# The merge pass: normalising by a scalar-tensor-tensor instruction with a repeated column instead of a tensor-scalar instruction

## The chip, the cores and the metric

The kernel runs on 1 core of one Trainium2 chip. The metric is the device time of one execution in microseconds (us). The kernel before takes 2075.54 us in the median of 3 runs (2075.48 to 2077.41).

## The reference

One layer of a gated cross-attention block works on x of 4 batches of 1024 tokens with 512 features, all in float32:

```
x = x + tanh(g_xattn) * attention(layernorm(x), ctx, ctx)     # 16 heads of 32, w_q, w_k, w_v, w_o with biases
x = x + tanh(g_ffn)  * ffn(layernorm(x))                      # 512 -> 2048 -> 512
layernorm(x) = (x - mean(x)) / sqrt(var(x) + 1e-5)            # over the 512 features of a token
ffn: h = x @ w1 + b1, rounded to multiples of 1/256; a piecewise-linear GELU of 33 points, rounded;
     h @ w2 + b2, rounded
```

The change touches the second layernorm, the one between attention and the feed-forward part.

## The kernel before

The program has three passes. The front pass projects q, k and v and computes attention (to about 1305 us of the span). The merge pass (function `merge_pass`, about 1308 to 1448 us) multiplies the attention output by w_o, adds it to x, normalises, and transposes the result. The feed pass does the feed-forward part (from 1451 us). The passes hand over through arrays in device memory.

TensorE multiplies float32 values as sums of three products of rounded high parts and low remainders. So operands are split: ScalarE copies the high part (`o_high`, L1032, and for the feed-forward weights L1063), and VectorE or GpSimd subtracts it to get the low part (`o_low`, L1079, on VectorE; L1018 on GpSimd).

The merge pass goes over 16 chunks of 256 tokens. A chunk has two tiles of 128 tokens on the 128 partitions by 512 features. Each engine has its own program, written out by hand, and runs it in order; semaphores join them. For chunk n:

- TensorE (PE): `transposes` of chunk n-1 (8 matmuls, L1151), then `project` of chunk n+1 (24 matmuls, L1136).
- VectorE (DVE): x2 = gate * product + x for both tiles (L1092, from PSUM), the statistics (L1097), a copy (L1099) and the aggregation (L1101), then `o_low` of chunk n+2 (L1079), which waits for ScalarE's `o_high` of n+2, then the normalisation of both tiles (L1110), which waits for GpSimd's reciprocal deviation `rstd`, for the earlier transposes and for the earlier squares.
- ScalarE (ACT): the sums of squares of the normalised tiles of chunk n-1 (L1054), `turned` (L1042, the transposed result from PSUM to SBUF), `o_high` of n+2 (L1032), and the high part of a share of the feed-forward weights (L1063).
- GpSimd (POOL): var + eps (L1012) and the power -0.5 (L1014) of chunk n, the bias added to both x tiles of chunk n+1 (L1006, twice), and the low part of the weight share (L1018).
- SyncE (SP): loads of the attention output, of x and of the weight share, and stores of x2 and of the transposed result; 512 KB each, five of them for a chunk.

The order on each engine is fixed by these programs; there is no planner. Buffers of `xn`, `mv` and `rstd` are single, so chunk n+1 cannot be normalised before TensorE and ScalarE have read chunk n.

In the feed pass, lines that serve as measures of the same kinds of instruction are L1375 (GpSimd, a subtraction with two SBUF sources, 128x512), L1396 and L1437 (VectorE, tensor-scalar, SBUF to SBUF, 128x512), and L1444 (VectorE, scalar-tensor-tensor with a scalar per partition and two sources in SBUF, 128x512).

Of the kernel before, what the change touches and what calls it, by code (L numbers as in the profile page):

```python
# [25 lines left out]
ALU = mybir.AluOpType  # L26
# [3 lines left out]
P = 128  # L30
BATCH, SEQ, D = 4, 1024, 512
# [37 lines left out]
def words(ap):  # L69

    return ap.bitcast(F32)
# [777 lines left out]
def merge_pass(nc, wf_hi, wf_lo, norms, x, oT, woT, bo, g_x, wff, x2_out, xnT):  # L849
# [12 lines left out]
    with ExitStack() as ctx:  # L862
# [12 lines left out]
        x2 = m.sb("x2", [P, 2, TT, D])  # L875
        xn = m.sb("xn", [P, TT, D])
# [3 lines left out]
        mv = m.sb("mv", [P, TT, 2])  # L880
        rstd = m.sb("rstd", [P, 2, TT])
# [25 lines left out]
        xn_done = m.sem("xn_done")  # L907
# [16 lines left out]
        def steps(engine, step):  # L924
            for s in range(2):
                step(0, s)
            with engine.Fori(0, LOOPS) as i:
                for s in range(2, BODY + 2):
                    step(i, s)
            for s in range(2, NCH - BODY * LOOPS + 1):  # L930
                step(LOOPS, s)

        def exists(i, s):
            return not isinstance(i, int) or 0 <= BODY * i + s < NCH

        def started(i, s):

            return not isinstance(i, int) or BODY * i + s >= 2
# [135 lines left out]
        @block.vector  # L1074
        def _(dve):
            def o_low(i, s):
                if exists(i, s):
                    dve.wait_ge(o_hi_done, BODY * i + s + 1)
                    nc.vector.tensor_tensor(o_lo[:, s % 2], ot[:, s % 2], words(o_hi[:, s % 2]),  # L1079
                                            ALU.subtract).then_inc(o_lo_done, 1)  # L1080

            def step(i, s):
                if not exists(i, s):
                    return
                n, par = BODY * i + s, s % 2

                dve.wait_ge(xb_done, TT * n + TT)
                if started(i, s):
                    dve.wait_ge(x2_stored[par], DMA * (BODY // 2 * i + s // 2))
                for t in range(TT):  # L1090
                    dve.wait_ge(po_done, TT * n + t + 1)
                    nc.vector.scalar_tensor_tensor(out=x2[:, par, t], in0=po[par][t][:], scalar=gate_t[:], in1=xt[:, par, t],  # L1092
                                                   op0=ALU.mult, op1=ALU.add).then_inc(x2_done, 1)

                for t in range(TT):
                    dve.wait_ge(x2_done, TT * n + t + 1)
                    nc.vector.bn_stats(stats[:, t], x2[:, par, t]).then_inc(stats_done, 1)  # L1097
                dve.wait_ge(stats_done, TT * n + TT)
                nc.vector.tensor_copy(carry[:], stats[:, 0, 0:1])  # L1099
                for t in range(TT):  # L1100
                    nc.vector.bn_aggr(mv[:, t], stats[:, t]).then_inc(aggr_done, 1)  # L1101
                o_low(i, s + 2)

                if not isinstance(i, int) or n >= 1:
                    dve.wait_ge(tp_done, TB * n)
                    dve.wait_ge(norm_done, TT * n)
                dve.wait_ge(aggr_done, TT * n + TT)
                dve.wait_ge(rstd_done, 2 * n + 2)
                for t in range(TT):
                    nc.vector.tensor_scalar(xn[:, t], x2[:, par, t], mv[:, t, 0:1], rstd[:, 1, t:t + 1],  # L1110
                                            ALU.subtract, ALU.mult).then_inc(xn_done, 1)

            o_low(0, 0)
            for k in range(KD):
                dve.wait_ge(wo_hi_done, k + 1)
                nc.vector.tensor_tensor(wo_lo[:, k], wo_raw[:, k], words(wo_hi[:, k]), ALU.subtract).then_inc(wo_lo_done, 1)
            dve.wait_ge(gate_done, 1)
            nc.vector.tensor_scalar(bo_all[:], bo_all[:], gate_t[:], None, ALU.mult).then_inc(bias_done, 1)
            o_low(0, 1)
            steps(dve, step)  # L1120

        @block.tensor
# [509 lines left out]
```

## Time and profile before

| | |
|---|---|
| median of 3 runs | 2075.54 us |
| the profiled execution | 2075.48 us |
| its span, first to last instruction | 2073.7 us |
| busy in the span: PE, DVE, ACT, POOL | 1986.0, 1559.7, 1059.5, 976.0 us |
| mean granted clock of TensorE | 0.984 |
| stretch of the merge pass | about 1308 to 1448 us |

The profile lists, for every instruction, its engine, its line, the tile it writes and the tiles it reads (`mrg_xn<-mrg_x,mrg_mv,mrg_rstd`), start and duration. A duration runs from the moment the instruction is released to its end, so it holds any time for which the instruction stands in the engine without moving data. "Idle before" is time in which the engine had nothing in hand, with what ended it.

### The profile page before, as it was taken

What the parts mean: (1) busy time and instruction counts of PE and PEld (TensorE: products, weight loads), DVE (VectorE), ACT (ScalarE), POOL (GpSimd) and SP (SyncE); (2) the same over time, 40 slices, a digit from 0 to 9 for tenths busy, and PEclk for the clock granted to TensorE, in tenths of its full rate; (3) what the DMA queues carried; (4) which work ended last, traced back from release to release, by engine and by line L of the source; (5) the groups of instructions that cost most, each with busy time, mean ns of one, the idle gap of its engine ahead of it and who ended that gap; (6) DMA issues with size and microseconds to landing.
All of it is one profiled execution on the core that took longest, in us unless ns stands there. A gap on an engine that the chain in (4) does not pass through costs nothing. (4 is left out here: it accounts for less than half of the span.)

```text
span 2073.7 us, 31961 instructions
## 1 busy us (share of the span) xinstructions
PE 1986.0 (96%) x10594; PEld 1251.4 (60%) x10594; DVE 1559.7 (75%) x2595; ACT 1059.5 (51%) x1398; POOL 976.0 (47%) x405
## 2 busy tenths in 40 slices
PE   7999999999999999999999999687899999999997
PEld 6888874444444444444444444465688888888886
DVE  6455657787767787777877875587779888888876
ACT  3232225555545555455555556355656556557554
POOL 1000007566656666566666667587234334334332
PEclk9999999999999999999999999899899999999999
DMA  6749367033303333123333000797101101101110
GB/s 248 262 163 317 139 200 157 7 83 83 78 24 66 83 83 80 37 56 78 83 82 78 12 12 12 237 339 270 67 1 62 61 0 61 61 3 57 62 41 22
DMA packets 117718, 200.20 MB, mean 97 GB/s; under 512 B 7632, under 2 KB 41424, under 8 KB 117584
## 3 DMA queue, kind: packets, MB, share of 16 engines
q1 hardware_dynamic: 117584, 198.48, 33.2%
q8 instruction: 76, 1.25, 0.3%
q14 instruction: 58, 0.48, 0.1%
HBM read 122.43 MB, written 75.50 MB: 95 GB/s over the span
## 5 line engine op out<-in xcount | busy, mean ns | idle before, releaser
L200 DVE TENSOR_REDUCE att_mx<-att_sm 128x1 f32<-128x512 f32 x1024 | 670.9, 675 | 206.4 <-PE att_sm L189 206.1
L660 POOL TENSOR_TENSOR att_psum<-att_probs 128x2048 f32<-128x2048 f32 x127 | 582.2, 4584 | 404.4 <-PE att_den L811 351.5
L696 ACT ACTIVATE att_probs<-att_st 128x1024 f32<-128x1024 f32 x512 | 497.4, 1022 | 428.0 <-PE att_st L770 367.2
L189 PE MATMUL att_sm<-att_ks,att_qs 96*128 96x512 f32 x1024 | 453.0, 449 | 5.7 <-DVE att_mx L200 5.4
L1375 POOL TENSOR_TENSOR ffn_a<-ffn_a,ffn_v 128x512 f32<-128x512 f32 x128 | 219.9, 1718 | 385.0 <-DVE ffn_v L1396 385.0
L189 PEld LDWEIGHTS att_sm<-att_ks,att_qs 96*128 96x128 f32 x1024 | 190.0, 188 | 343.1 <-DVE att_mx L200 221.1
L770 PE MATMUL att_st<-att_qs,att_ks 98*128 98x512 f32 x1024 | 324.5, 400 | 6.8 <-issue 4.5
L786 PE MATMUL att_o<-att_probs,att_vg 128*32 128x512 f32 x2048 | 276.6, 612 | 0.1
L770 PEld LDWEIGHTS att_st<-att_qs,att_ks 98*128 98x128 f32 x1024 | 194.8, 191 | 45.0 <-issue 11.0
L1318 ACT ACTIVATE ffn_g<-ffn_v,ffn_lower_bias 128x512 f32<-128x512 f32 x128 | 93.1, 728 | 233.9 <-DVE ffn_v L1396 233.9
L1529 PE MATMUL ffn_h<-ffn_x_hi,wf_hi 128*128 128x512 f32 x512 | 205.2, 401 | 4.3 <-DVE ffn_x_lo L1450 4.3
L1545 PE MATMUL ffn_acc<-wf_lo,ffn_y 128*128 128x512 f32 x512 | 203.1, 397 | 0.0
L1545 PE MATMUL ffn_acc<-wf_hi,ffn_y 128*128 128x512 f32 x512 | 202.4, 395 | 0.0
L1529 PE MATMUL ffn_h<-ffn_x_lo,wf_hi 128*128 128x512 f32 x512 | 202.3, 395 | 0.0
L1529 PE MATMUL ffn_h<-ffn_x_hi,wf_lo 128*128 128x512 f32 x512 | 201.7, 394 | 0.0
L811 PE MATMUL att_den<-att_psum,att_ones 128*32 128x256 f32 x2032 | 162.4, 392 | 0.0
L732 DVE RECIPROCAL att_den<-att_den 128x64 f32<-128x64 f32 x256 | 136.2, 538 | 27.3 <-ACT att_den L706 22.3
L1406 DVE TENSOR_TENSOR ffn_g<-ffn_g 128x512 f32<-128x512 f32 x128 | 104.9, 819 | 64.7 <-ACT ffn_g L1319 64.7
L378 POOL TENSOR_TENSOR prj_rstd<-prj_mv,prj_eps_half 128x4 f32<-128x4 f32 x8 | 1.6, 201 | 246.4 <-DVE prj_mv L454 246.4
L1529 PEld LDWEIGHTS ffn_h<-ffn_x_hi,wf_hi 128*128 128x128 f32 x512 | 97.2, 190 | 27.0 <-DVE ffn_x_lo L1450 4.4
L1529 PEld LDWEIGHTS ffn_h<-ffn_x_lo,wf_hi 128*128 128x128 f32 x512 | 96.7, 189 | 24.9
L1529 PEld LDWEIGHTS ffn_h<-ffn_x_hi,wf_lo 128*128 128x128 f32 x512 | 96.7, 189 | 22.6
(135 smaller groups left out, 2699.2 us busy)
## 6 DMA issues: line engine op xcount, KB each, us to landing
att_qs<-q_hi SPq DMA_DIRECT2D x64, 256.0 KB, 9.9
att_ks<-k_hi SPq DMA_DIRECT2D x32, 512.0 KB, 9.8
prj_ct<-in_ctxT SPq DMA_DIRECT2D x8, 1024.0 KB, 9.6
prj_xt<-in_x SPq DMA_DIRECT2D x8, 1024.0 KB, 11.8
k_hi<-prj_kh SPq DMA_DIRECT2D x8, 1024.0 KB, 5.0
k_lo<-prj_kl SPq DMA_DIRECT2D x8, 1024.0 KB, 7.1
v<-prj_vt SPq DMA_DIRECT2D x8, 1024.0 KB, 4.4
att_qs<-q_lo SPq DMA_DIRECT2D x32, 256.0 KB, 8.3
```

The lines of the kernel that those rows point to most:

```text
L189: nc.tensor.matmul(self.sm_ps[n % 2][:], self.qs[g][0:STACK, half, j, st * P:(st + 1) * P], self.ks[g][0:STACK, j, th * NT:(th + 1) * NT], ...
L200: nc.vector.tensor_reduce(self.mx2[h % 2][:, i // SB, i % SB:i % SB + 1], self.sm_ps[n % 2][:], AX_X, ALU.max).then_inc(self.sm_read, 1)
L660: nc.gpsimd.tensor_tensor(psum[q % 2][:], probs[:, slot], probs[:, slot + 1], ALU.add).then_inc(sum_done, 1)
L696: nc.scalar.activation(probs[:, s % PS, 2 * p:2 * p + 2], st_ps[p][:], ACT.Exp, scale=SCALE).then_inc(exp_done, 1)
L732: ins = nc.vector.reciprocal(den[h % 2][:, e * E8:(e + 1) * E8], den[h % 2][:, e * E8:(e + 1) * E8])
L770: mm = nc.tensor.matmul(st_ps[p][:, j % 2], ks[g][0:MROWS, j, kt * P:(kt + 1) * P], qs[g][0:MROWS, half, j], start=True, stop=True)
L786: mm = nc.tensor.matmul(o_ps[j * DH:(j + 1) * DH], vg[g][:, kt, j * DH:(j + 1) * DH], probs[:, s % PS, j], start=(kt == 0), stop=(kt == KT ...
L811: mm = nc.tensor.matmul(den_ps[j * DH:(j + 1) * DH, cols], ones[:], psum[q % 2][:, j, cols], start=first and part == 0, stop=last and part ...
L1375: nc.gpsimd.tensor_tensor(a[:, b], a[:, b], v[:, b], ALU.subtract).then_inc(f_done, 1)
L1406: nc.vector.tensor_tensor(g1[:, b], g1[:, b], g0[:, b], ALU.subtract).then_inc(d_done, 1)
L1529: mm = nc.tensor.matmul(h_ps[s % HB][:], lhsT, rhs, start=(j == 0), stop=(j == len(products) - 1))
L1545: mm = nc.tensor.matmul(acc[t][:], lhsT, rhs, start=(f == 0 and j == 0), stop=(f == KF - 1 and j == len(products) - 1))
```

## The change

Both tiles of a chunk are normalised in one instruction each, before and after: (x2 - mean) * rstd. Before, it is a `tensor_scalar`: one tensor source (x2) and two scalars per partition (mean and rstd). After, it is a `scalar_tensor_tensor`: x2 is the first tensor source, the mean is the scalar, and rstd, a column of one element per partition, is read as a second tensor source of 512 elements with a step of zero. Source, destination, type, semaphores and their values stay the same.

```diff
                 for t in range(TT):
-                    nc.vector.tensor_scalar(xn[:, t], x2[:, par, t], mv[:, t, 0:1], rstd[:, 1, t:t + 1],
-                                            ALU.subtract, ALU.mult).then_inc(xn_done, 1)
+                    nc.vector.scalar_tensor_tensor(out=xn[:, t], in0=x2[:, par, t], scalar=mv[:, t, 0:1],
+                                                   in1=rstd[:, 1, t:t + 1].broadcast_to([P, D]),
+                                                   op0=ALU.subtract, op1=ALU.mult).then_inc(xn_done, 1)
```

On VectorE, in the unrolled end of the merge pass (`mrg_` names its tiles), the difference of the two programs reads:

```order
 L1101 BN_AGGR mrg_mv<-mrg_stats 128x2 x2
 L1079 TENSOR_TENSOR mrg_o_lo<-mrg_ot,mrg_o_hi 128x1024
-L1110 TENSOR_SCALAR mrg_xn<-mrg_x,mrg_mv,mrg_rstd 128x512 x2
+L1110 SCALAR_TENSOR_TENSOR mrg_xn<-mrg_x,mrg_mv,mrg_rstd 128x512 x2
 L1092 SCALAR_TENSOR_TENSOR mrg_x<-mrg_po,mrg_gate_t,mrg_xt 128x512 x2
 L1097 BN_STATS mrg_stats<-mrg_x 128x6 x2
```

Nothing moves: the two instructions stand where they stood, and the other engines have the same instructions in the same order.

## Rows read from the trace of the kernel before

**Rows 1.** The page's head, its slices and the chain that ended last.
```profile
span 2073.7 us, 31961 instructions
PE   7999999999999999999999999687899999999997
PE 29%; DVE 0%; DMA 0%; SPq 0%; issue 0%; ACT 0%; DVEq 0%
```

**Rows 2.** Busy time by engine, granted clock, DMA share and rate in one stretch.
```profile
core 0: us, PE busy (x) PEld busy (x) DVE busy (x) ACT busy (x) POOL busy (x), PEclk, DMA share, GB/s
1343.00:1420.00 77.00, 66.82 (x321) 52.57 (x320) 69.06 (x101) 43.46 (x81) 69.32 (x51) 1.00 1.00 341
```

**Rows 3.** Waits in 1343 to 1421 us: us in total, times, longest.
```profile
ACT mrg_squares L1054 <- DVE mrg_xn L1110: 31.4, 10, 3.3
PE mrg_tp L1151 <- DVE mrg_xn L1110: 10.2, 10, 1.1
DVE mrg_o_lo L1079 <- ACT mrg_o_hi L1032: 8.3, 11, 0.8
```

**Rows 4.** Timeline of one chunk, VectorE: start, duration (us), line, operation.
```profile
1391.40 1.50 DVE L1110 TENSOR_SCALAR mrg_xn<-mrg_x,mrg_mv,mrg_rstd 128x512 f32<-128x512 f32 x1
1392.82 1.40 DVE L1092 SCALAR_TENSOR_TENSOR mrg_x<-mrg_po,mrg_gate_t,mrg_xt 128x512 f32<-128x512 f32 x2
...
1395.51 0.24 DVE L1101 BATCH_NORM_AGGREGATE mrg_mv<-mrg_stats 128x2 f32<-128x6 f32 x2
1396.54 1.23 DVE L1079 TENSOR_TENSOR mrg_o_lo<-mrg_ot,mrg_o_hi 128x1024 fp32r<-128x1024 f32 x1 [0.79 <-ACT mrg_o_hi L1032]
1397.68 2.94 DVE L1110 TENSOR_SCALAR mrg_xn<-mrg_x,mrg_mv,mrg_rstd 128x512 f32<-128x512 f32 x2
```

**Rows 5.** The same chunk on ScalarE.
```profile
1393.02 0.63 ACT L1054 ACTIVATE mrg_squares<-mrg_xn 128x512 bf16<-128x512 f32 x1 [3.29 <-DVE mrg_xn L1110]
...
1395.45 1.06 ACT L1032 ACTIVATE mrg_o_hi<-mrg_ot 128x1024 fp32r<-128x1024 f32 x1
```

**Rows 6.** The same chunk on GpSimd.
```profile
1391.15 1.46 POOL L1006 TENSOR_TENSOR mrg_xt<-mrg_xt,mrg_bo_all 128x512 f32<-128x512 f32 x1
1392.58 2.57 POOL L1018 TENSOR_TENSOR wf_lo<-mrg_raw,wf_hi 128x1024 f32 x1
1395.83 0.20 POOL L1012 TENSOR_TENSOR mrg_rstd<-mrg_mv,mrg_consts_t 128x2 f32<-128x2 f32 x1 [0.68 <-DVE mrg_mv L1101]
...
1396.79 3.55 POOL L1006 TENSOR_TENSOR mrg_xt<-mrg_xt,mrg_bo_all 128x512 f32<-128x512 f32 x2
```

**Rows 7.** Lines over the whole run: ns min/median/max, first and last start.
```profile
L1110 DVE TENSOR_SCALAR mrg_xn<-mrg_x,mrg_mv,mrg_rstd x32: 534/1498/2457, 1328.5 to 1444.5; 128x512 f32<-128x512 f32 x32
L1006 POOL TENSOR_TENSOR mrg_xt<-mrg_xt,mrg_bo_all x32: 1283/1460/2137, 1318.2 to 1436.3; 128x512 f32<-128x512 f32 x32
L1396 DVE TENSOR_SCALAR ffn_v<-ffn_a x128: 410/417/427, 1468.3 to 2054.1; 128x512 int32<-128x512 int32 x128
```

**Rows 8.** L1110 and L1006, the first instruction of a pair (one instruction each).
```profile
L1110 DVE TENSOR_SCALAR mrg_xn<-mrg_x,mrg_mv,mrg_rstd x1: 1522/1522/1522, 1390.0 to 1390.0; 128x512 f32<-128x512 f32 x1
L1006 POOL TENSOR_TENSOR mrg_xt<-mrg_xt,mrg_bo_all x1: 2101/2101/2101, 1389.1 to 1389.1; 128x512 f32<-128x512 f32 x1
```

**Rows 9.** L1444 and L1375 in the feed pass, alone and beside each other.
```profile
L1444 DVE SCALAR_TENSOR_TENSOR ffn_x<-ffn_x_raw,ffn_gate_t,ffn_x x2: 742/742/743, 1557.7 to 1558.3; 128x512 f32<-128x512 f32 x2
L1444 DVE SCALAR_TENSOR_TENSOR ffn_x<-ffn_x_raw,ffn_gate_t,ffn_x x2: 739/1268/1796, 1562.4 to 1564.2; 128x512 f32<-128x512 f32 x2
1561.34 2.35 POOL L1375 TENSOR_TENSOR ffn_a<-ffn_a,ffn_v 128x512 f32<-128x512 f32 x1 [4.22 <-DVE ffn_v L1396]
1561.78 0.76 DVE L1437 TENSOR_SCALAR ffn_x_raw<-ffn_x_raw 128x512 f32<-128x512 f32 x2
1562.45 2.46 DVE L1444 SCALAR_TENSOR_TENSOR ffn_x<-ffn_x_raw,ffn_gate_t,ffn_x 128x512 f32<-128x512 f32 x2
```

**Rows 10.** The last chunk's pair: VectorE, and GpSimd beside it.
```profile
1442.08 2.91 DVE L1110 TENSOR_SCALAR mrg_xn<-mrg_x,mrg_mv,mrg_rstd 128x512 f32<-128x512 f32 x2 [1.20 <-POOL mrg_rstd L1014]
1441.92 2.34 POOL L1018 TENSOR_TENSOR wf_lo<-mrg_raw,wf_hi 128x1024 fp32r<-128x1024 f32 x1
```

## The prediction

> **What bounds the kernel now.** I read the page first. The span is 2073.7 us and TensorE is busy nine tenths or more in nearly all of its slices of 52 us; the dip in slices 26 to 29 (1296 to 1503 us) is the merge pass and what lies at its two ends [rows 1]. The chain that ended last begins only in the feed pass, so it says nothing of the stage that is changed; but the feed pass cannot start before the merge pass has stored, so a microsecond more or less on the merge pass's own loop is one in the total.
>
> Then I took a steady stretch of the merge pass. In 1343 to 1420 us VectorE is busy 69.06 of 77 us, GpSimd 69.32, TensorE 66.82, and the DMA engines are at a share of 1.00 [rows 2]. No engine is plainly the bound, so the loop has to be found in the waits: ScalarE's squares wait 31.4 us for the normalised tile in 10 chunks, TensorE's transposes wait 10.2 us for the same tile, and VectorE's `o_low` waits 8.3 us for ScalarE's `o_high` [rows 3]. Nothing of size waits for a DMA.
>
> That is a closed loop of two engines. Followed through one chunk: the normalisation pair ends at 1391.40 + 1.50 = 1392.90 [rows 4]; ScalarE starts the squares at 1393.02, and behind them come the transposed result and `o_high`, which ends at 1395.45 + 1.06 = 1396.51 [rows 5]; `o_low` starts at 1396.54, the next pair at 1397.68, and that ends at 1397.68 + 2.94 = 1400.62 [rows 4]. So one turn is 3.61 (ScalarE) + 1.17 (`o_low`, up to the start of the pair) + 2.94 (the pair) = 7.72 us, and the pair is on it with its full length. VectorE's other work (L1092 to L1101) lies beside ScalarE's part and ends at 1395.75, 0.79 us before `o_low` can start. GpSimd's rstd is ready at about 1396.8, 0.9 us before the pair needs it [rows 6].
>
> **Why the pair takes 2.94 us.** A tensor-scalar instruction of this size from SBUF to SBUF takes 417 ns where GpSimd is idle (128 of them), and L1110 itself 534 at its shortest, but 1498 in the median [rows 7]. The rest is standing still. The first of the pair starts at 1389.96 and ends 1.52 later, at 1391.48; GpSimd's first bias addition runs from 1389.10 for 2.10, to 1391.20 (one turn of 7.72 before the start at 1397.68) [rows 4, 8]. So it ends 0.28 us behind GpSimd's instruction. GpSimd's second addition, from 1391.15 for 1.46 instead of the 1.283 of an undisturbed one, ends at 1392.61, and the second of the pair ends 0.29 behind that, at 1392.90 [rows 4, 6, 7]. The two engines take turns: VectorE, GpSimd's first, VectorE's first, GpSimd's second, VectorE's second. Each tensor-scalar holds the turn only about 1.46 - 1.28 = 0.18 us beyond GpSimd's own start.
>
> **The change, part by part.** It removes 32 tensor-scalar instructions and adds 32 scalar-tensor-tensor ones at the same places with the same waits. No wait, DMA, buffer or other instruction moves. What changes is how long each works, and whether it still takes turns with GpSimd.
>
> *Whether.* L1444 is the same kind of instruction: one scalar per partition, two sources in SBUF, 128x512. Alone it takes 742 ns; where GpSimd's L1375 is under way it takes 1796 [rows 9]. L1375 ends at 1561.34 + 2.35 = 1563.69, L1444 at 1562.45 + 1.80 = 1564.24, 0.55 us behind it. So such an instruction stands behind GpSimd just as L1110 does now, and the new form keeps the turns. The one difference is that its second source is a column with step zero, which no row shows; I take it as a source like another.
>
> *How long.* Behind a GpSimd instruction the old form ends 0.28 us after it and the new kind 0.55 [rows 8, 9]: +0.27 for the first of the pair. GpSimd's second addition starts its work after the first of the pair has read, so it too comes 0.27 later; the second of the pair ends behind that, again 0.55 instead of 0.28. The pair ends 0.27 + 0.27 = 0.54 us later, and grows from 2.94 to 3.48. The bounds for this term: if GpSimd doesn't have to wait for the new form, only the last 0.27 counts; if the first of the pair holds GpSimd off to its very end, 0.55 behind GpSimd's first addition, where now the hold is 0.18, GpSimd's second comes 0.37 later, and the pair 0.37 + 0.27 = 0.64; a column that is read more slowly than a full tensor would add without a bound that the rows give, and I take none of it, since 742 ns for 512 elements with full sources is the nearest row.
>
> *What lies beside it.* Nothing hides it. Seen from the pair's end, all that follows (squares, `o_high`, `o_low`, L1092 to L1101, rstd) keeps its distance, so its slacks of 0.79 and 0.9 us neither shrink nor help. GpSimd's weight share, 2.57 us behind the second addition, starts later with the pair and ends at the same distance before rstd is wanted: the 0.68 us that L1012 waits stay [rows 6]. TensorE's wait before the transposes grows from 1.1 to about 1.6. DMA gets more time for the same bytes.
>
> *The sum.* 15 of the 16 chunks have this pair behind GpSimd's additions: 15 x 0.54 = 8.1. In the last there are no more additions: the first of its pair stands behind the weight share, which ends at 1441.92 + 2.34 = 1444.26 (+0.27), and the second takes 534 ns alone [rows 7, 10], in the new form 742 (+0.21): 0.48. Together 8.6 us. The loop of one chunk hangs on that of the one before through all 16, the last without `o_low` too, where the pair waits for rstd. The profiled execution took 2075.48 us, 1.8 more than its span and 0.06 less than the median: 2075.48 + 8.6 = 2084.1 us.
>
> **A rule weighed against the rows.** The Trainium skill, "SBUF — State Buffer", section "Who interferes with whom", says that a VectorE instruction with two SBUF inputs contends with a GpSimd instruction that reads SBUF, and that the second to issue is blocked until the first has finished. If I take "finished" at its word, GpSimd's second addition would start work only at the end of the first of the pair, 0.28 behind GpSimd's first in the old form; it has a wait of 0.18, so it starts before that end. By the page's wording the new form would cost the upper of the two bounds, 0.64 for the pair and 15 x 0.64 + 0.48 = 10 us in all; by the value that I take, 8.6.
>
> **The rivals.**
>
> *A. VectorE keeps the turn between the two of the pair (faster).* GpSimd's L1375 was released at 1561.34, yet two L1437 released at 1561.78 and later ran undisturbed, 0.76 for both, and only then GpSimd worked [rows 9]. So the engine that waits longer does not always come next. If the second of the new pair went right behind the first, it would not stand behind GpSimd's second addition: the pair would be 1.20 (behind GpSimd's first) + 0.52 + 0.74 = 2.46 us, 0.48 less than now, and 15 x 0.48 = 7 us less in all: 2068.3. It decides where the new form leaves less room between two of them than the old. Against it: all of the 30 L1110 in front of which an addition stood waited for it (median 1498), and behind two L1437 the L1444, which also fetches a scalar first, lost its turn. The page named above has whoever issues first win, which speaks against A; the L1437 rows differ from it.
>
> *B. No turns any more (faster).* If the zero-step column doesn't count as a second source, the pair would run undisturbed, 2 x 0.74 less the overlap, about 1.4 us, 1.54 less. TensorE then stops it: 66.82 of 77 us busy is 6.69 us of each 7.71 [rows 2], so at most 1.0 us a chunk is won, 14 to 15 us: about 2061. The DMA share of 1.00 speaks for less. The Trainium skill, "Perfetto Trace Analysis", section "Optimizing Scalar/DVE Operations", names only two-port instructions as holders of the port shared with GpSimd, and "VectorE: DVE Perf Modes" says that a two-source float32 instruction is none; by these two B would hold. L1444 at 1796 ns speaks against it.
>
> *C. GpSimd isn't held off.* Only the last 0.27 of each pair counts: 15 x 0.27 + 0.48 = 4.5, 2080.0.
>
> *D. Nothing measurable.* The pair's length is swallowed somewhere, for instance since the loop isn't closed as I read it, or A in some chunks and the forecast in others. 2075.5.
>
> *E. TensorE's clock.* The granted clock is 1.00 in the stretch with a wait of 1.1 us in every chunk [rows 2, 3]. Should it fall to the lower of its two levels, 1.2 GHz, with waits of 1.6, TensorE's 6.69 us would be twice that and the pass up to 80 us longer. Nothing in these rows shows it near.
>
> **How the numbers follow.** This kernel's measurement can tell 0.2%, 4.2 us, from no change. Forecast 0.70; C 0.07; A 0.09; B 0.05; D 0.07; E 0.02. C is at the border of slower and same, and I count 0.05 of it as slower: slower 0.77, same 0.09, faster 0.14. The range leaves out A, B, E and most of D, and holds C's upper part and the forecast with its bounds of 0.45 to 0.75 a chunk: 2079 to 2088.
>
> **What the profile of the changed kernel would show.** L1110 as a scalar-tensor-tensor with a median near 1.77 us (now 1498), and 742 for the last; a pair of 3.48 us in the timeline; L1006 with its second of a pair at about 1.73 instead of 1.46; a chunk every 8.25 us instead of 7.72; the wait of the transposes at 1.6 us; the wait of `o_low` for `o_high` unchanged at 0.8 and that of L1012 at 0.7; the merge pass 8.6 us longer, both others unchanged. A second of the pair near 740 ns would show A; a median of 740 for all, and a chunk of under 7 us, B; an L1006 that stays at 1.46, C. The forecast is wrong if the column with step zero takes a turn of another length than a full source, or none.

## The result

The changed kernel takes 2083.31 us in the median of 7 runs (2081.51 to 2088.25), the kernel before 2077.84 in 7 runs (2075.48 to 2080.49), the three given before the change among them; the ratio is 1.0029, with a 95% interval of 1.0017 to 1.0041. Timed once more in 5 runs against 9, it was 1.0042 (1.0028 to 1.0056). So the change makes the kernel slower by 0.3 to 0.4%: the medians differ by 5.5 us the first time and by 8.8 the second.

The profiled execution of the changed kernel is its slowest, 2088.25 us with a span of 2086.5. That is 12.8 us above the span before, more than the timed difference. Where the spans part has to be read by stage. The normalisation line of the changed kernel over the whole run, with those of GpSimd's additions and weight share (ns min/median/max, first and last start):

```profile
L1110 DVE SCALAR_TENSOR_TENSOR mrg_xn<-mrg_x,mrg_mv,mrg_rstd x32: 740/1754/2727, 1333.0 to 1457.0; 128x512 f32<-128x512 f32 x32
L1006 POOL TENSOR_TENSOR mrg_xt<-mrg_xt,mrg_bo_all x32: 1278/1718/2135, 1321.7 to 1448.0; 128x512 f32<-128x512 f32 x32
L1018 POOL TENSOR_TENSOR wf_lo<-mrg_raw,wf_hi x16: 2340/2840/2854, 1335.8 to 1454.2; 128x1024 f32 x10, 128x1024 fp32r<-128x1024 f32 x6
```

Against [rows 7]: L1110 from 1498 to 1754 ns in the median, L1006 from 1460 to 1718. The first pair starts at 1333.0 instead of 1328.5, 4.5 us later, before the change has done anything; the last pair starts its second instruction at 1457.0 and ends at 1457.7, against 1442.08 + 2.91 = 1444.99 before [rows 10]. From the first start to the last end the pairs take 124.7 us instead of 116.5: 8.3 us more. From there to the end of the span both kernels take 628.7 us. So 8.3 of the 12.8 us lie in the merge pass and 4.5 in the front pass.

One chunk of the changed kernel on VectorE (start, duration in us, line, operation, idle before it):

```profile
1398.56 3.46 DVE L1110 SCALAR_TENSOR_TENSOR mrg_xn<-mrg_x,mrg_mv,mrg_rstd 128x512 f32<-128x512 f32 x2
1401.94 1.40 DVE L1092 SCALAR_TENSOR_TENSOR mrg_x<-mrg_po,mrg_gate_t,mrg_xt 128x512 f32<-128x512 f32 x2
...
1405.65 1.23 DVE L1079 TENSOR_TENSOR mrg_o_lo<-mrg_ot,mrg_o_hi 128x1024 fp32r<-128x1024 f32 x1 [0.78 <-ACT mrg_o_hi L1032]
1406.80 3.45 DVE L1110 SCALAR_TENSOR_TENSOR mrg_xn<-mrg_x,mrg_mv,mrg_rstd 128x512 f32<-128x512 f32 x2
```

The pair takes 3.46 us instead of 2.94 [rows 4], and the next starts 8.24 us later instead of 7.72. The idle time before `o_low` is 0.78, as before. The same chunk on GpSimd:

```profile
1397.68 3.78 POOL L1006 TENSOR_TENSOR mrg_xt<-mrg_xt,mrg_bo_all 128x512 f32<-128x512 f32 x2
1401.43 2.84 POOL L1018 TENSOR_TENSOR wf_lo<-mrg_raw,wf_hi 128x1024 f32 x1
1404.95 0.20 POOL L1012 TENSOR_TENSOR mrg_rstd<-mrg_mv,mrg_consts_t 128x2 f32<-128x2 f32 x1 [0.68 <-DVE mrg_mv L1101]
```

The two additions together grow from 3.55 to 3.78 us and the weight share from 2.57 to 2.84 [rows 6]. The first addition, which runs ahead of the pair, keeps its 2.1 us; the second (1.46, now 1.72) and the share stand 0.26 to 0.27 us longer behind an instruction of the pair. In all 15 chunks that have additions, both of the pair end 0.28 to 0.29 us behind the GpSimd addition that they waited for before the change, and 0.55 behind it after. The waits in 1343 to 1421 us (total, times, longest):

```profile
ACT mrg_squares L1054 <- DVE mrg_xn L1110: 38.0, 10, 3.8
PE mrg_tp L1152 <- DVE mrg_xn L1110: 15.2, 10, 1.6
...
DVE mrg_o_lo L1079 <- ACT mrg_o_hi L1032: 7.0, 9, 0.8
POOL mrg_rstd L1012 <- DVE mrg_mv L1101: 6.2, 9, 0.7
```

TensorE waits for the normalised tile 0.5 us more in each chunk than in [rows 3], and ScalarE's longest wait grows by 0.5; the two waits that should keep their length do.

### The profile page after: what moved, and what is told of

Same layout as the page of the kernel before. It is cut to its first block and busy times, and to the rows that moved or that the text cites. A ratio compares the mean times of both kernels' runs of the same rounds, so it can differ in the third digit from the quotient of the medians.

```text
span 2086.5 us, 31961 instructions
## 1 busy us (share of the span) xinstructions
PE 1990.7 (95%) x10594; PEld 1254.8 (60%) x10594; DVE 1568.7 (75%) x2595; ACT 1058.2 (51%) x1398; POOL 983.1 (47%) x405
## 5 line engine op out<-in xcount | busy, mean ns | idle before, releaser
L1530 PEld LDWEIGHTS ffn_h<-ffn_x_hi,wf_hi 128*128 128x128 f32 x512 | 97.1, 190 | 27.4 <-DVE ffn_x_lo L1451 4.8
L1546 PEld LDWEIGHTS ffn_acc<-wf_lo,ffn_y 128*128 128x128 f32 x512 | 96.2, 188 | 23.5
```

Of the source, the lines that this page charges most:

```text
L1530: mm = nc.tensor.matmul(h_ps[s % HB][:], lhsT, rhs, start=(j == 0), stop=(j == len(products) - 1))
L1546: mm = nc.tensor.matmul(acc[t][:], lhsT, rhs, start=(f == 0 and j == 0), stop=(f == KF - 1 and j == len(products) - 1))
```

## The experiments

The theory: the pair and GpSimd's instructions take turns, and the new form lengthens each turn by 0.26 us. What each run decides is in its expectation. "Merge stretch" is the time from the start of the first normalisation to the end of the last.

### The changed kernel again

> The changed kernel once more, timed. Turns theory (the pair L1111/L1110 takes turns with GpSimd's additions and grows from 2.94 to 3.46 us): the merge pass, from the start of its first pair to the end of its last, is 8.3 us longer than in the kernel before, and the median time is 6 to 9 us above the kernel before. Rival (part of the 12.8 us between the two profiled spans belongs to the change outside the merge pass, in the front pass, where the first pair starts 4.5 us later): the front pass is again 4 to 5 us longer than that of the kernel before, and the median 10 to 13 us above.

The pair took 3.46 us, the chunk 8.23, and the merge stretch 124.7 us, 8.3 above the kernel before. The median was 2084.16 against 2075.39, 8.8 us more, at the upper end of the theory's 6 to 9. The first pair started at 1331.5: 2.9 us late, where the first profile of the changed kernel had it 4.5 late. In the twelve profiles of this study, whose front pass is the same code, it starts anywhere from 1325.4 (`noadd_ts`) to 1335.0 (`vec_add_stt`), and at 1328.5, as in the kernel before, in one with the new form in it (`first_only`). What differs between them is how long TensorE's granted clock was at the lower of its two levels before 1295 us: 17 us in the three that start first (1325.4 to 1327.9), 20 to 24 in the next four (1328.5 to 1330.0), 27 in four more (1331.5 to 1334.3), 31 in the one that starts last. The stretch 820 to 880 us of `noadd_ts`, then of `vec_add_stt` (PE, PEld, DVE, ACT, POOL busy, granted clock, DMA share, GB/s):

```profile
820.00:880.00 60.00, 55.54 (x340) 24.64 (x338) 43.19 (x77) 29.00 (x33) 34.50 (x9) 0.97 0.20 45
820.00:880.00 60.00, 55.59 (x318) 24.86 (x318) 41.34 (x73) 27.35 (x30) 33.95 (x9) 0.91 0.15 34
```

The single profiles alone don't clear the change of it: the four with only the old form start at 1325.4 to 1328.5, the eight with the new one at 1328.5 to 1335.0, and why is not shown. The timed medians do, since they leave no room for it: new and old form differ by 5.5 and 8.8 us here, where the merge stretch differs by 8.3, and in the two pairs of runs timed further down by 6.3 and 0.8, where it differs by 6.6 and 0.7. The rival wanted a median 10 to 13 us above, and falls.

### Only one of the two tiles

```diff
                 for t in range(TT):
-                    nc.vector.tensor_scalar(...)
+                    if t == 0:          # second_only: t == 1
+                        nc.vector.scalar_tensor_tensor(...)
+                    else:
+                        nc.vector.tensor_scalar(...)
```

> Only the first tile of each pair is normalised by the new form. Turns theory: the first ends 0.54 us behind GpSimd's first addition, GpSimd's second addition takes 1.72 us instead of 1.46, the second of the pair keeps its 1.50; the pair takes 3.20 us and a steady chunk 7.98. Rival (the new form's own length is all that counts, GpSimd isn't held off by it): the second addition stays at 1.46, the pair at 2.94 and the chunk at 7.72.

> Only the second tile of each pair is normalised by the new form. Turns theory: GpSimd's second addition stays at 1.46 us, the second of the pair takes 1.76, the pair 3.20 and a steady chunk 7.98; GpSimd's weight share, which stands behind it, takes 2.84 us instead of 2.57. Rival (GpSimd isn't held off): the same pair, but the share stays at 2.57. With the run before, the two halves should add up to the 0.52 of both.

One chunk of `first_only` on VectorE, and the GpSimd instructions beside it:

```profile
1392.08 1.78 DVE L1111 SCALAR_TENSOR_TENSOR mrg_xn<-mrg_x,mrg_mv,mrg_rstd 128x512 f32<-128x512 f32 x1
1393.78 1.49 DVE L1115 TENSOR_SCALAR mrg_xn<-mrg_x,mrg_mv,mrg_rstd 128x512 f32<-128x512 f32 x1
...
1391.22 3.76 POOL L1006 TENSOR_TENSOR mrg_xt<-mrg_xt,mrg_bo_all 128x512 f32<-128x512 f32 x2
1394.95 2.57 POOL L1018 TENSOR_TENSOR wf_lo<-mrg_raw,wf_hi 128x1024 f32 x1
```

And of `second_only`:

```profile
1393.51 1.51 DVE L1115 TENSOR_SCALAR mrg_xn<-mrg_x,mrg_mv,mrg_rstd 128x512 f32<-128x512 f32 x1
1394.94 1.76 DVE L1111 SCALAR_TENSOR_TENSOR mrg_xn<-mrg_x,mrg_mv,mrg_rstd 128x512 f32<-128x512 f32 x1
...
1392.63 3.52 POOL L1006 TENSOR_TENSOR mrg_xt<-mrg_xt,mrg_bo_all 128x512 f32<-128x512 f32 x2
```

In the first, the second instruction of the pair is the old form with its old 1.49 us, and yet the pair takes 3.19: the 0.26 went through GpSimd, whose additions grew to 3.76 while its weight share stayed at 2.57. In the second, the additions keep 3.52, and the weight share behind the new form grows to 2.84 us. Both pairs take 3.19, both chunks 7.97, and the merge stretches 120.7 and 120.6 us: 4.2 and 4.1 above the kernel before, together the 8.3 of both. The rival of a GpSimd that isn't held off falls: it wanted 2.94 in `first_only`.

### A full tensor in place of the column

```diff
-                                                   in1=rstd[:, 1, t:t + 1].broadcast_to([P, D]),
+                                                   in1=bo_all[:],
```

> The new form with a full tensor of 512 elements (the bias) as second source instead of the column of step zero; so it doesn't multiply by the reciprocal deviation. Turns theory: the step makes no difference, the pair takes 3.46 us and a steady chunk 8.24, both within 0.03. Rival (the repeated column is read more slowly, or takes the turn for longer, than a full source): a pair that is shorter by 0.1 us or more.

The pair took 3.46 us, the chunk 8.24, the merge stretch 125.0 (124.7 with the column). Here a column with a step of zero holds its turn as long as a full tensor does, and counts as a second tensor source.

### No GpSimd instruction beside the pair

```diff
-    nc.gpsimd.tensor_tensor(xt[:, s % 2, t], xt[:, s % 2, t], bo_all[:], ALU.add).then_inc(xb_done, 1)
+    nc.gpsimd.tensor_tensor(xt[:, s % 2, t, 0:1], xt[:, s % 2, t, 0:1], bo_all[:, 0:1], ALU.add).then_inc(xb_done, 1)
...
                 if exists(i, s):
+                    pool.wait_ge(xn_done, TT * n + TT)
                     pool.wait_ge(share_hi, n + 1)
```

> The old form (tensor-scalar), and no GpSimd instruction beside the pair: the additions of the bias are cut to one column of 512 (so 511 columns are left without the bias) and the weight share waits until the pair is done. Turns theory: the pair takes about 0.9 us (2 x 534 less their overlap) instead of 2.94; the loop over ScalarE then takes 3.61 + 1.17 + 0.9 = 5.7, TensorE's 6.7 us take over, and a steady chunk takes 6.7 to 7.0. Rival (the 2.94 us have another cause, such as the two scalars per partition): the pair stays above 2 us.

> The same with the new form (511 columns of the bias left out, the weight share behind the pair). Turns theory: the pair takes 1.40 us (2 x 742 less their overlap), 0.5 more than the old form here, but the ScalarE loop is 6.2 and still under TensorE's 6.7, so that a chunk takes the same 6.7 to 7.0 as with the old form and the merge pass is within 2 us of it. Rival (the new form costs the loop its length wherever it stands): the chunk is 0.5 us longer than with the old form, the merge pass 8.

The normalisation lines of `noadd_ts` and `noadd_stt` over the run, and each one's stretch 1343 to 1400 us (PE, PEld, DVE, ACT, POOL busy, granted clock, DMA share, GB/s):

```profile
L1111 DVE TENSOR_SCALAR mrg_xn<-mrg_x,mrg_mv,mrg_rstd x32: 530/546/556, 1325.4 to 1421.4; 128x512 f32<-128x512 f32 x32
1343.00:1400.00 57.00, 57.00 (x284) 47.02 (x283) 44.72 (x87) 37.56 (x71) 38.07 (x44) 1.00 1.06 400
```
```profile
L1111 DVE SCALAR_TENSOR_TENSOR mrg_xn<-mrg_x,mrg_mv,mrg_rstd x32: 744/747/751, 1334.3 to 1431.0; 128x512 f32<-128x512 f32 x32
1343.00:1400.00 57.00, 57.00 (x281) 46.78 (x280) 47.11 (x89) 37.05 (x69) 43.38 (x45) 1.00 1.06 397
```

No instruction of 32 stands behind GpSimd any more: 546 and 747 ns in the median, pairs of 1.01 and 1.41 us. (GpSimd's additions of one column still stand behind VectorE, up to 1.2 us where the shortest take 0.2, but nothing on the loop waits for them.) TensorE is busy in all 57 us, a chunk takes 6.5 us in both, a little under the 6.7 to 7.0 that I expected, and the merge stretches are 96.5 and 97.4 us. So about 20 us of the merge pass go together with the turns, until TensorE is the limit. And the new form, 0.4 us longer in each pair, costs 0.9 us here, where the pair takes no turns and TensorE sets the pace. (The times of 2052.76 and 2062.32 us differ for the front pass, where the first pair starts at 1325.4 and 1334.3.)

### GpSimd's program in another order

With the whole computation again: the additions of chunk n+1 stand ahead of rstd of chunk n, and the weight share behind a wait for the pair.

```diff
             def step(i, s):
                 n = BODY * i + s
+                add_bias(i, s + 1)
                 if exists(i, s):
                     pool.wait_ge(aggr_done, TT * n + TT)
...
-                add_bias(i, s + 1)
                 if exists(i, s):
+                    pool.wait_ge(xn_done, TT * n + TT)
                     pool.wait_ge(share_hi, n + 1)
```

> The whole computation with the old form, with GpSimd's program in another order: additions of chunk n+1, then rstd of n, then a wait for the pair of n, then the weight share of n. Turns theory: the pair stands alone and takes 0.9 us; GpSimd's additions now fall on the statistics and on o_low, which may wait for one of them, so a steady chunk takes 6.8 to 7.2 us instead of 7.72, the merge pass 8 to 14 us less, about 2064 in all. Rival (the gain is given back: o_low stands behind both additions, or the DMA engines, at a share of 1.00 before, allow no faster chunk): a chunk of 7.5 or more and no gain over 3 us.

> The same order of GpSimd's program with the new form. Turns theory: the pair takes 1.40 us; the price of the new form over the old one is at most its own 0.5 us a chunk (if the pair is still on the loop, 8 us in all) and nothing of it comes from GpSimd; 2064 to 2072. Rival: the new form costs the same 8 us as in the kernel's own order, whatever GpSimd does, by taking turns elsewhere.

`moved_ts` took 2079.94 us against 2075.14, ratio 1.0021 (1.0011 to 1.0030), and `moved_stt` 2086.20, ratio 1.0045 (1.0031 to 1.0059). The theory had said 2064 and 2064 to 2072: both missed by 14 us or more. There was no gain but a small loss, and the old form came out as its rival had it. One chunk of `moved_ts` on GpSimd, and VectorE beside it:

```profile
1378.31 2.39 POOL L1019 TENSOR_TENSOR wf_lo<-mrg_raw,wf_hi 128x1024 f32 x1 [1.42 <-DVE mrg_xn L1111]
1380.67 3.51 POOL L1006 TENSOR_TENSOR mrg_xt<-mrg_xt,mrg_bo_all 128x512 f32<-128x512 f32 x2
1384.41 0.71 POOL L1015 TENSOR_TENSOR mrg_rstd<-mrg_rstd,mrg_consts_t 128x2 f32<-128x2 f32 x1
...
1381.67 1.37 DVE L1080 TENSOR_TENSOR mrg_o_lo<-mrg_ot,mrg_o_hi 128x1024 fp32r<-128x1024 f32 x1 [0.78 <-ACT mrg_o_hi L1033]
1385.26 1.00 DVE L1111 TENSOR_SCALAR mrg_xn<-mrg_x,mrg_mv,mrg_rstd 128x512 f32<-128x512 f32 x2 [2.22 <-POOL mrg_rstd L1015]
```

The pair does take 1.00 us, near the theory's 0.9. But I had not put the loop over GpSimd together: weight share, both additions (one of them standing behind `o_low`, 3.51 instead of 2 x 1.28), rstd, then the pair, for which the weight share waits 1.42. It takes 8.23 us, and VectorE now waits 2.22 us for rstd. What the shorter pair gave was taken back by a new wait. Between the two forms the merge stretch differs by 126.2 - 119.6 = 6.6 us, 0.41 a chunk, which is their own difference of 1.41 - 1.00: on a loop, but without turns in the pair, only that counts. In `moved_stt` TensorE waited up to 2.1 us for the tile in a chunk, and its granted clock fell: the mean of 1343 to 1420 us is 0.91, with short stretches at the lower of its two levels, where all the other profiles have 1.00.

```profile
1343.00:1420.00 77.00, 64.38 (x280) 50.74 (x280) 49.70 (x91) 38.21 (x73) 59.86 (x45) 0.91 0.92 305
```

It cost nothing that shows, since the 6.6 us are accounted for without it; the loop over GpSimd set the pace, not TensorE.

### The additions on VectorE

```diff
+            def add_bias(i, s):
+                if exists(i, s):
+                    dve.wait_ge(x_in[s % 2], DMA * (BODY // 2 * i + s // 2 + 1))
+                    for t in range(TT):
+                        nc.vector.tensor_tensor(xt[:, s % 2, t], xt[:, s % 2, t], bo_all[:], ALU.add).then_inc(xb_done, 1)
...
                     nc.vector.bn_aggr(mv[:, t], stats[:, t]).then_inc(aggr_done, 1)
+                add_bias(i, s + 1)
                 o_low(i, s + 2)
...
                 if exists(i, s):
+                    pool.wait_ge(xn_done, TT * n + TT)
                     pool.wait_ge(share_hi, n + 1)
```

The first two parts stand in VectorE's program, the last in GpSimd's, from which the additions are taken out.

> The whole computation with the old form; the two additions of the bias (chunk n+1) move from GpSimd to VectorE, between the aggregation of chunk n and o_low, and GpSimd's weight share waits until the pair is done. Turns theory: VectorE takes no turns any more; its work in a chunk is 5.1 us (pair 1.0, L1092 1.4, statistics 1.3, aggregation 0.3, o_low 1.1) plus 1.25 for the additions, 6.4; the chunk takes 6.5 to 6.9 us, the merge pass 13 to 18 us less than in the kernel before, about 2060. Rival (the order matters, not the turns, as when GpSimd's program was reordered; VectorE becomes the bound): a chunk of 7.5 us or more, no gain.

> The same with the new form. Turns theory: the pair takes 1.40 us instead of 1.0, VectorE's work 6.8 us a chunk, so that VectorE is now near or at the bound: a chunk of 6.7 to 7.2, up to 0.4 us more than the old form in this order, 0 to 6 us in the median. Rival (the new form costs its 0.52 us a chunk and 8 us in all wherever it stands): 8 us above the old form in this order.

`vec_add_ts` took 2054.35 us against 2075.79, ratio 0.9901 (0.9884 to 0.9917); `vec_add_stt` 2055.17, ratio 0.9900 (0.9883 to 0.9916). Both beat the kernel before by about 21 us (the merge stretch by 19.4 and 18.7), more than the 13 to 18 that I had written down, with nothing of the computation left out. One chunk of `vec_add_ts` on VectorE, then a wait and the stretch 1343 to 1400 us:

```profile
1376.44 1.33 DVE L1077 TENSOR_TENSOR mrg_xt<-mrg_xt,mrg_bo_all 128x512 f32<-128x512 f32 x2
1377.70 1.22 DVE L1070 TENSOR_TENSOR mrg_o_lo<-mrg_ot,mrg_o_hi 128x1024 fp32r<-128x1024 f32 x1
1378.83 0.99 DVE L1108 TENSOR_SCALAR mrg_xn<-mrg_x,mrg_mv,mrg_rstd 128x512 f32<-128x512 f32 x2
1379.74 1.55 DVE L1089 SCALAR_TENSOR_TENSOR mrg_x<-mrg_po,mrg_gate_t,mrg_xt 128x512 f32<-128x512 f32 x2
...
ACT wf_hi L1054 <- DMA mrg_raw<-in_wff: 18.3, 9, 2.2
...
1343.00:1400.00 57.00, 57.00 (x280) 46.84 (x279) 54.50 (x108) 37.34 (x68) 32.70 (x28) 1.00 1.06 400
```

VectorE has no gap in these rows, though it took on 1.33 us of work a chunk; TensorE is busy throughout, and the largest wait is one for a load. A chunk takes 6.50 us and the merge stretch 97.1; in `vec_add_stt` 6.49 and 97.8, where I had expected a chunk of 6.7 to 7.2. The new form's price is 0.7 us in the merge stretch and 0.8 in the medians of 4 runs each, which this measurement can't tell from nothing. The rival's 8 us fall.

## Why the prediction was right

- The time, 2084.1, against a measured median of 2083.31 (and 2084.16 in the second session): the sign and the mechanism hold, and the size nearly. That the time came within 1 us is in part luck: I added 8.6 us to the profiled execution of 2075.48, the lowest of the seven runs, whose median is 2077.84. The measured difference is 5.5 us there, and 8.8 in the second session. The merge stretch, which doesn't have the front pass's scatter in it, is 8.3 us longer in both profiles of the changed kernel: 15 x 0.52 + 0.48, against 15 x 0.54 + 0.48 in the sum.
- The loop over ScalarE. Turn, chunk and slacks came as forecast: a chunk of 8.23 us (8.25 forecast), 0.78 us before `o_low`, 0.69 before L1012, 1.5 before the transposes (1.6).
- Turns. The pair takes 3.46 us (3.48): `first_only` and `second_only` show each +0.26 by itself, the first handed on through GpSimd, the second through the pair's end. The bounds of 0.45 to 0.75 us a chunk under "How the numbers follow" don't come out of the working, which has 0.27 and 0.64; the measured 0.52 lies in both.
- Step zero. The one thing that no row of before showed, taken as a source like another, is one, as `full_source` shows.
- The last chunk: 740 ns for its second instruction (742 forecast).
- Where it missed: "both others unchanged". The front pass of the profiled execution was 4.5 us longer, and I had no term for its scatter. The timed medians leave no room for such an effect of the change, as said above; why the single profiles with the new form start later is open.
- Where it missed in a rival: in B, I let the DMA share of 1.00 at 341 GB/s speak for less gain, and TensorE's 6.69 us a chunk be the floor. Without turns the DMA engines moved 400 GB/s, and the chunk took 6.50: busy time read beside waits was no floor. The turns were thus worth 19 to 20 us of the merge pass, where B's arithmetic allowed 14 to 15.

Of the rivals, A (VectorE goes twice) and B (no turns) would have needed pairs of 2.46 and 1.4 us; no pair behind an addition was under 3.36. C (GpSimd isn't held off) would have left L1006 at 1.46 for the second of a pair; it is 1.72. D would have needed an unchanged chunk. In E the clock would have dropped; it is 1.00 in this stretch, though TensorE waits 0.5 us more a chunk (E was nearer than "nothing in these rows" made it: `moved_stt` has 0.91):

```profile
1343.00:1420.00 77.00, 61.77 (x300) 48.66 (x300) 69.70 (x94) 40.12 (x76) 70.13 (x47) 1.00 0.97 324
```

The rule of the Trainium skill ("SBUF — State Buffer", "Who interferes with whom") that I weighed holds for who contends: an instruction with two SBUF inputs and a GpSimd one that reads SBUF took turns in every chunk. Its wording that the second waits until the first has finished would, by the prediction's estimate, have made the pair 0.64 us longer; measured are 0.52. In the trace GpSimd's second addition loses 1.72 - 1.28 = 0.44 us, while the first of the pair ends 0.55 us behind GpSimd's first addition; whether the turn passes before that end, or GpSimd's instruction gets under way while it waits, the rows don't separate. By the two pages that B rested on, the Trainium skill's "Perfetto Trace Analysis" ("Optimizing Scalar/DVE Operations"), which names a two-port instruction as the holder, and "VectorE: DVE Perf Modes", the new form would have taken no turns; the pair of 3.46 us against 1.41 without additions beside it decides against that.

Why two L1437 of the feed pass overtook a GpSimd instruction that had been released earlier [rows 9] was not tried, and stays open. They do so in 7 places of the kernel before; in 7 others an L1437 released 0.4 us behind L1375 stood behind it, for 1.53 us.

## What to carry to other kernels

Read a VectorE instruction's duration against the same instruction in a place where GpSimd is idle: of 1.50 us only 0.53 was work and the rest standing in turn, and the same turns were what GpSimd's 1.46 instead of 1.28 showed. When the two engines work beside each other on SBUF, even an instruction of VectorE that nobody there waits for counts with its length, since GpSimd hands it on to the next. Where they take no turns, a form costs only its own length, and that only if it is on the loop: the two forms compared here differed by 6.6 us with the pair on the loop (`moved`) and by under 1 us with TensorE as the limit (`noadd`, `vec_add`). And before an instruction is made cheaper or dearer, ask whether its neighbour on GpSimd need be there at all: moving the additions onto VectorE, 1.3 us a chunk for an engine that was busy in 69 of 77 us, made the kernel 1% faster, while merely reordering GpSimd's program moved the wait elsewhere.

## What was not expected of the hardware

- The front pass, identical in all kernels, brought the first normalisation anywhere between 1325.4 and 1335.0 us, the later the longer the granted clock had been at its lower level (17 to 31 us); which of the two follows from the other is not shown. A difference of spans of two single profiles has this scatter of up to 10 us in it; a stretch inside the program had under 0.1 us between two profiles of the changed kernel (124.75 and 124.73).
- A DMA share of 1.00 at 341 GB/s was no limit: in the same pass of `noadd_ts` and `vec_add_ts`, where the loop ran faster, the DMA engines reached a share of 1.06 at 400 GB/s.
